# Reordering VectorE's token norm and regating GpSimd's low-half subtractions in a fused audio-tower kernel

**Profile.** How to read it: one execution, slowest core, us unless ns; L and a number is a source line. 1 busy time by engine, 2 the same in 40 slices (tenths; PEclk the granted TensorE clock), 3 DMA queues, 4 the chain that set the end, 5 groups by cost and what they waited for, 6 DMA issues and landing times. The chain is left out here.

```text
span 1006.6 us, 23164 instructions
## 1 busy us (share of the span) xinstructions
PE 929.2 (92%) x6194; PEld 772.9 (77%) x6195; DVE 715.4 (71%) x2386; ACT 500.8 (50%) x1449; POOL 229.1 (23%) x214
## 2 busy tenths in 40 slices
PE   5789999999999999999999999952999999999996
PEld 3667787787877887877887887742888888888885
DVE  3587688678678778868868867645666766766774
ACT  3366666657566566657666676520222222322321
POOL 3423332132223223223223223211011011011011
PEclk9799999999999999999999999985999999999999
DMA  7065555345434445435525526377847577881110
GB/s 263 18 188 188 191 168 180 94 125 177 125 125 146 147 122 160 156 92 159 187 63 168 172 67 187 135 274 305 311 153 294 191 280 294 322 323 54 41 35 6
DMA packets 73785, 168.31 MB, mean 167 GB/s; under 512 B 11435, under 2 KB 33714, under 8 KB 70648
## 3 DMA queue, kind: packets, MB, share of 16 engines
q1 hardware_dynamic: 56448, 146.15, 42.1%
q0 software_dynamic: 8064, 13.26, 4.3%
q10 hardware_dynamic: 9208, 8.21, 2.8%
HBM read 104.00 MB, written 64.55 MB: 167 GB/s over the span
## 5 line engine op out<-in xcount | busy, mean ns | idle before, releaser
L520 POOL TENSOR_TENSOR raw<-raw,raw_hi 128x512 fp32r<-128x512 f32 x96 | 125.0, 1302 | 322.6 <-DVE nmax L876 165.6
L626 ACT ACTIVATE probs<-probs,nmax 125x125 f32<-125x125 f32 (+2 forms) x384 | 188.1, 495 | 9.8 <-DVE nmax L876 9.8
L682 ACT ACTIVATE sg<-gs 128x512 f32<-128x512 f32 x62 | 39.2, 632 | 198.6 <-DVE gs L1093 198.6
L582 ACT ACTIVATE aT_hi<-pv 128x375 fp32r<-128x375 f32 x64 | 31.1, 486 | 173.3 <-PE pv L1288 173.3
L887 DVE TENSOR_SCALAR probs<-probs,rinv 125x125 f32<-125x125 f32 (+2 forms) x384 | 112.3, 350 | 4.5
L1137 PE MATMUL aux<-nT_hi,wq_hi 128*128 128x376 f32 x256 | 97.4, 380 | 1.5 <-DVE nT_lo L775 1.5
L1288 PE MATMUL pv<-probsT,vv 125*64 125x375 f32 (+2 forms) x768 | 95.4, 382 | 1.1 <-DVE probsT L892 0.7
L1137 PE MATMUL aux<-ew,actT_hi 128*128 x496 | 95.8, 291 | 0.4 <-DVE ys L1105 0.4
L569 POOL DMA_INDIRECT out_rows<-yo,ids x31 | 30.2, 974 | 282.5 <-DVE yo L1112 273.7
L1288 PEld LDWEIGHTS pv<-probsT,vv 125*64 125x64 f32 x768 | 49.6, 136 | 52.3 <-issue 41.7
L1137 PE MATMUL sA<-kk,qq 64*125 64x375 f32 (+1 forms) x256 | 70.2, 394 | 20.1 <-DVE probsT L892 11.1
(11 more groups left out here) (212 smaller groups left out, 2476.2 us busy)
## 6 DMA issues: line engine op xcount, KB each, us to landing
raw<-in_w SPq DMA_DIRECT2D x96, 256.0 KB, 3.5
expert_w_hi<-raw_hi SPq DMA_DIRECT2D x96, 256.0 KB, 2.0
expert_w_lo<-raw SPq DMA_DIRECT2D x96, 256.0 KB, 2.4
ew<-expert_w_hi SPq DMA_DIRECT2D x8, 3072.0 KB, 10.7
ew<-expert_w_lo SPq DMA_DIRECT2D x8, 3072.0 KB, 10.4
ew<-in_b SPq DMA_DIRECT2D x8, 1024.0 KB, 4.7
xT_in<-in_xT SPq DMA_DIRECT2D x8, 750.0 KB, 4.7
hs<-token_rows ACTq DMA_DIRECT2D x31, 130.0 KB
```

The costliest lines, as they stand in the source:

```text
L520: pool.tensor_tensor(raw[:, i, :].bitcast(F32R), raw[:, i, :], raw_hi[:, i, :].bitcast(F32), ALU.subtract).then_inc(chunk_lo_made, 1)
L582: return nc.scalar.activation(dst, src, ACT.Copy)
L626: last = nc.scalar.activation(s, s, ACT.Exp, bias=nmax[:, h % 4, t:t + 1], scale=-1.0, accum_out=rsum[:, h % 4, t:t + 1])
L682: nc.scalar.activation(sg[:, j, :], gs[:, j, :], ACT.Sigmoid).then_inc(gated, 1)
```

**Timings so far.**

| | before |
|---|---|
| median of 3 runs | 1006.72 us (1006.2 to 1007.16) |
| the profiled execution's own time | 1008.67 us |
| its span in the profile | 1006.6 us |
| TensorE busy | 929.2 us (92%) |
| VectorE busy | 715.4 us (71%) |
| ScalarE busy | 500.8 us (50%) |
| GpSimd busy | 229.1 us (23%) |
| mean granted TensorE clock | 0.974 |

**Task.**

```python
h = _L0_tok_ref(x, ...)                       # strided conv + mean, layer norm with gamma and beta
h = h + _L0_attn_ref(_layernorm(h), ...)      # causal attention, 16 heads
h = h + _L0_ffn_ref(_layernorm(h), ...)       # router, top-1 expert, gated two-layer net
# token norm
x = (x - mu) * rsqrt(var + EPS) * gamma + beta
# attention
score = einsum('bihd,bjhd->bijh', q, k) / D ** 0.5
wmat = softmax(score * mask + 1e30 * (mask - 1.0), axis=2)
out = einsum('bijh,bjhd->bihd', wmat, v) @ W_out
# experts
top1 = argmax(softmax(x @ router_w + router_b))
out = out + where(top1 == i, (a * sigmoid(g)) @ w2[i] + b2[i], 0)
```

**Modification.** In VectorE's order, the scale and shift of the next batch's token norm (tiles z and h1, pair 3) and the normalising into n1 (pair 5) move from behind the first head's division to the end of the pair, behind the second head's division and the units of the third place. The placing of rows (routing of the batch before, pair 7) moves from the end of the pair to behind the first head's division. On GpSimd the odd chunk's subtraction, which waited for the first head's division, now waits for the pair's first maximum, as the even chunk's does.

```diff
--- before.py
+++ after.py
@@ -512,10 +512,7 @@
                     pool.wait_ge(chunk_hi_made, b * N_CHUNKS + (k + 1))
                     stand_alone(pool)
                     p = k // 2 + 1
-                    if k % 2 == 0:
-                        pool.wait_ge(masked, nth(b, NT * H, NT * 2 * p))
-                    else:
-                        pool.wait_ge(probs_ready, nth(b, H, 2 * p))
+                    pool.wait_ge(masked, nth(b, NT * H, NT * 2 * p))
                     i = k % N_SPLIT
                     pool.tensor_tensor(raw[:, i, :].bitcast(F32R), raw[:, i, :], raw_hi[:, i, :].bitcast(F32),
                                        ALU.subtract).then_inc(chunk_lo_made, 1)
@@ -910,16 +907,10 @@
                         probs_T(2 * pp, pb)
                     if 0 in rels:
                         divide(2 * p, b)
-                    if p == 3 and 1 in rels:
-                        affine_norm(b + 1)
+                    if p == 7 and -1 in rels:
+                        place_rows(b - 1)
                     if p == 7 and 0 not in rels and 1 in rels:
                         low_halves(range(4, 6))
-                    if p == 5 and 1 in rels:
-                        ve.wait_ge(rstd_made, nth(b + 1, 2, 1))
-                        normalise(n1, lambda t: h1[:, bass.ds(((b + 1) % 2) * (NT * D) + t * D, D)], 1)\
-                            .then_inc(normed, 1)
-                        if 0 not in rels:
-                            low_halves(range(3, 4))
                     for un in units_of(places[1], rels):
                         take(un, b)
                     if prel in rels:
@@ -939,6 +930,14 @@
                         norm_stats(0, b + 1, stats_made, nth(b + 1, 2 * NT, NT - 1), veps_made)
                         if 0 not in rels:
                             low_halves(range(2, 3))
+                    if p == 3 and 1 in rels:
+                        affine_norm(b + 1)
+                    if p == 5 and 1 in rels:
+                        ve.wait_ge(rstd_made, nth(b + 1, 2, 1))
+                        normalise(n1, lambda t: h1[:, bass.ds(((b + 1) % 2) * (NT * D) + t * D, D)], 1)\
+                            .then_inc(normed, 1)
+                        if 0 not in rels:
+                            low_halves(range(3, 4))
                     if p == 5 and -1 in rels:
                         choose(b - 1)
                     if p == 4 and 1 in rels:
@@ -949,8 +948,6 @@
                             V.bn_stats(st6[:, 1, t, :], h1[:, bass.ds(((b + 1) % 2) * (NT * D) + t * D, D)])\
                                 .then_inc(stats_made, 1)
                         norm_stats(1, b + 1, stats_made, nth(b + 1, 2 * NT, 2 * NT - 1), veps_made)
-                    if p == 7 and -1 in rels:
-                        place_rows(b - 1)
 
             ve.wait_ge(pool_const, N_CONST)
             ve.wait_ge(vec_made, 1)
```

**Predicted.** TensorE, nearly always busy in phase one, was taken as the bound. At most 9 us of removed waits would be waited off inside pair 4, losing 0 to 0.1 us a batch, under 1 us in all: 1006.5 us, within 1002.5 to 1008.8.

**Outcome.** The kernel now needs 0.52% less time.

| | before | after |
|---|---|---|
| median of the 7 runs timed side by side | 1007.16 us (1006.2 to 1008.47) | 1002.02 us (999.1 to 1004.83) |
| ratio, 95% interval | | 0.9948 [0.9934, 0.9961] |
| the profiled execution's own time, and its span | 1008.67, 1006.6 us | 999.1, 997.4 us |
| VectorE busy | 715.4 us | 701.9 us |

The kernel became 0.5% faster, 5.1 us by the medians, where 1006.5 us, practically no change, was forecast.

What follows compares the result with a forecast made beforehand.

Steps and rivals of the forecast that it cites:

- the wait on the copy: Pair 4's scores wait 1.3 us a batch for VectorE's copy of the second transposed head; removal saves at most 9 us.
- pair 4 gives it back: Maxima 0.7 us later and scores waiting on ScalarE were to use up the gain; 0 to 0.1 us lost a batch.
- The likeliest way to a faster kernel: VectorE's idle time filled more, maxima no later, about half the removed wait stays, near 1002.5 us; faster had chance 0.30.
- the stretch of z: First z on VectorE takes 2.29 us during GpSimd's odd subtraction, h 1.28; the change takes off about 1.0 us.
- its seven waits: TensorE's waits for the second transposed head's copy, counted as about one a batch at pair 4, 8.9 us in total.
- n1 and the placing of rows: Moved VectorE code, said to delay or advance nothing TensorE waits for in the list of waits; given nothing.

**Why the prediction was wrong, and where it was right.**

Main cause of the outcome: the placing of rows, moved from the end of pair 7 to behind the first division. Moved alone it made the kernel 3.8 us faster by the ratio (0.9962 [0.9947, 0.9977]; medians 1002.99 against 1007.85 us); with it alone put back, the changed kernel took 1007.15 us, ratio 0.9991 [0.9981, 1.0001]. It gains at two places, the drain after the last pair and the turns of VectorE's loop, which holds batches 1 to 6 and jumps back five times. The prediction gave this move nothing and forecast 1006.5 us.

**Right: the wait on the copy goes, and pair 4 gives it back.** The forecast was that removing 1.3 us of TensorE's wait a batch (9 us in all) would be cancelled inside pair 4, since VectorE then idles before the copy and the norm stands ahead of the next maxima. Forecast: maxima 0.7 us later, exponentials 0.06 later, 0 to 0.1 us lost a batch. Measured: 0.65 us, 0.12 us and, as the loss of pair 4 less the gain of pair 3, (62.88 - 53.66) - (64.31 - 55.74) = 0.65 us lost in six batches. The two waits that were to take the gain back are there: the transposes wait 0.77 us for the maxima in each of the six, and pair 5's scores 0.46 us for ScalarE's copy, where they had waited 0.38 to 0.40. With the norm moves and the gate alone, the pair steps are the same. The likeliest way to a faster kernel was named as half of this wait staying removed, near 1002.5 us; that this is close to the 1002.02 us measured is luck, for none of it stayed.

**Right: the stretch of z.** VectorE's scale of the token norm, z, took 2.29 us while GpSimd subtracted and takes 1.27 now. VectorE is busy 13 us less in all, yet the norm moves and the gate alone, which hold this saving, gained under 1 us. The Trainium skill ("SBUF — State Buffer", section "SBUF: two separate sides") says that a VectorE instruction with two SBUF inputs and a GpSimd instruction that reads SBUF exclude each other for a whole instruction. The trace before agrees: the subtraction ran from 465.29 to 466.74 us, and the second of the three instructions of z, begun at 465.52, ended 0.28 us behind it and took 1.50 us, where the third took 0.48. In the changed kernel none of the 24 takes over 0.481 us. Whether the later z or the earlier subtraction parted the two was not tried.

**Small miss: batch 0.** The sum went by a list of TensorE's waits from 110 us on, which leaves batch 0 out, and took its seven waits for one a batch in pair 4; six were that, in batches 1 to 6. In batch 0, which has no units or norm of an earlier batch, pair 4 waited 1.18 us too, pairs 3 to 5 gain 1.2 us and no later pair takes it back. With the cancelling pairs that leaves the half microsecond or so that the norm moves are worth in the traces; the medians give 0.7 us, which is not clear of noise.

**Wrong: "n1 and the placing of rows delay or advance nothing TensorE waits for in the list of waits; I give them nothing."** This is the step that failed, and for two reasons.

First, the list of TensorE's waits had been read from 110 to 660 us, and the drain lies behind it. There TensorE stood 9.2 us on VectorE's last rows, and VectorE 5.9 us on the scatter of the rows of the batch before, since both use one buffer. GpSimd's scatter waits for the row positions, the last product of the placing of rows. With that code ahead the scatter starts 7.67 us after the last pair's scores instead of 9.51, and the wait falls to 4.1 us. With the placing ahead in the last batch alone the kernel gained 1.9 us (ratio 0.9981 [0.9968, 0.9993]).

Second, the turns of the loop, which the prediction did not look at. Before each of five batches VectorE's timeline showed 3.1 to 3.3 us of "issue", idle time without a visible wait, ahead of the first maximum. From the branch that jumps back to the first maximum it is 3.05 to 3.3 us, before and after; what moves is the branch. Before, it came 0.43 us ahead of the next scores, only after the short instructions of the placing of rows had ended, and this code ends in two waits for its own results; with three divisions last, behind which nothing waits, VectorE's sequencer passed the branch 1.45 to 1.48 us ahead of the scores, while two of the divisions had still to start. The instruction queue's first transfer, 1.0 us behind the branch, and the first maxima moved up with it by about 1 us. Three of the five turns had slack for most of that microsecond and lost only 0.05 to 0.12 us; the rest is in batches 2 and 3, where a second transfer, behind the scatter's, came so late that pair 0 took 12.0 to 12.1 us instead of 10.6. There the list of waits that had been read did hold a sign, 1.4 us of transposes waiting for maxima. Pair 0 was that long in three profiles with the placing of rows at the loop's end, and 10.6 us in the three with it ahead. With the placing ahead and the scatter held back by a wait to where it had been, only the turn was left to gain, and the kernel gained 2.9 us (ratio 0.9971 [0.9962, 0.9981]).

The parts add up in the traces: 3.1 us at the turns, 1.2 in batch 0 and 1.7 in the drain (from the last pair's scores to the transposes of the last rows 24.85 and 23.14 us), less 0.65 in pairs 3 and 4, make 5.3 us; the medians differ by 5.1, and the interval of the ratio goes from 3.9 to 6.6 us.

The Trainium skill ("Runtime: NRT & Kernel Launch", section "Instruction fetch mechanics") says that a taken branch whose target is not in the instruction memory's two pages must wait for a DMA fetch of the target. The trace agrees so far: a packet of the instruction queue follows each branch by 1.0 us and precedes each restart by about 2 us. That the target lies outside the two pages no run here shows.

Left open: why the second transfer is late in batches 2 and 3 but not in 4 to 6, under the same scatter. The order of branch, transfer and restart is shown; that the transfer is what VectorE waits for is argued from this order, for the packets bear no engine's name. That the two waits at the end held the branch back is read from the code; no run took them out alone.

**What to carry to other kernels.**

A wait list cut to the steady part leaves out the drain, and what frees a buffer for the last batch is on the path there even when it is far off it in the loop: look at every wait of the first and last iteration before giving a moved instruction zero. At the turn of a loop, read "issue" as a stop that can be shifted, and look for the branch in the trace: it came a microsecond earlier here when the body ended in instructions behind which nothing waits, and not in a chain of short ones with waits behind them. And a removed wait is worth only what the next engine in the ring leaves: follow the moved work to the next point where it is waited for, as pair 4 showed.

**What the runs showed of the hardware beyond that.**

The first scores of batch 0 started at 38.82 us before and 35.78 after, though the order up to there is the same. In the other four profiles they started at 38.79, 37.10, 36.53 and 38.96, with no regard to the edit. The same 16 matmuls of the convolution, and TensorE's clock, by stretches (us, busy time and count, granted clock, DMA share, GB/s), before and then after:

```profile
13.00:20.00 7.00, 6.27 (x16) 1.00 0.61 207
20.00:33.50 13.50, 2.91 (x11) 0.58 0.37 116
```

```profile
13.00:20.00 7.00, 3.72 (x16) 1.00 0.82 259
20.00:30.50 10.50, 2.79 (x10) 0.61 0.32 116
```

The same matmuls took 6.27 and 3.72 us. The clock's column prints 1.00 there in both, but the durations inside this stretch (in ns, least, median and most) are those of two clocks; before and then after:

```profile
L1137 PE MATMUL aux<-wc,xT_in x10: 631/631/631, 14.2 to 18.0; 128*125 128x256 f32 x10
```

```profile
L1134 PE MATMUL aux<-wc,xT_in x11: 379/379/379, 14.0 to 16.2; 128*125 128x256 f32 x11
```

One started every 0.43 us against every 0.22 us, so TensorE ran at the lower of its two levels (1.2 of 2.4 GHz) here before and at the upper after. It had worked since 6.4 us in both, and the durations fell to 379 or 380 ns at 18.85 us before and at 12.28 us after. In the six profiles the first scores come in the order of that time: 12.28, 14.01, 14.41, 18.66, 18.85 and 19.00 us, and the scores at 35.78, 36.53, 37.10, 38.79, 38.82 and 38.96. In the second stretch, after TensorE had idled for the norm of the first batch, the granted clock was at about 0.6 on average, mostly at the lower level, in both.

So a single profile of this kernel can differ by 3 us at its start alone, and the 9.2 us between the two profiled executions are no measure of the change. A further 1.1 us of them lies in the experts' part, from the transposes of the first gathered rows to the last matmul 300.75 us before and 299.67 after: in its first 10 us the granted clock was 0.66 before and 0.75 after. That part took between 299.97 and 301.60 us in the other four profiles; whether the change has a share in it is not shown.
